# A graph attention layer on one core: the bias scalar summed by GpSimd and one matmul, and another order of the second node group on ScalarE and VectorE

## The edit

Before, ScalarE spreads b1, as columns, over 128 x 256 elements (`repeat_b1`), and TensorE multiplies that with the attention columns in two float32 matmuls and adds b2 in a third (`weigh_b1`), ahead of the transposes of group 1. After, GpSimd multiplies the columns of b1 with those of a1 and a2, adds the two halves and adds b2 on one partition; TensorE sums over the partitions with one float32 matmul against ones (`sum_ab`), behind the transposes of group 1. On ScalarE, root and normalisation of group 1 come ahead of the copy of the spread b1 (`keep_b1`), and the copy of the two scalars (`keep_ba`) comes behind `relu_T(1)`. On VectorE, the second half of the statistics of group 2 comes ahead of `invert(1)`, and the aggregation of group 2 is left behind `normalise(1)`.

```diff
+        ab = sb("ab", [P, 2, KC])
+        ab_sum = sb("ab_sum", [P, 2])
...
 # GpSimd
+            pool.wait_ge(acol_kept, 3)
+            pool.tensor_tensor(ab[:, :, :], acol[:, A1:A2 + 1, :], acol[:, B1, :].unsqueeze(1).broadcast_to([P, 2, KC]),
+                               ALU.mult).then_inc(pool_c, 1)
+            pool.wait_ge(pool_c, 4)
+            pool.tensor_tensor(ab_sum[:, :], ab[:, :, 0], ab[:, :, 1], ALU.add).then_inc(pool_c, 1)
+            pool.wait_ge(pool_c, 5)
+            pool.wait_ge(row_in, 16)
+            pool.tensor_tensor(ab_sum[0:1, 0:1], ab_sum[0:1, 0:1], v_row[0:1, 3 * F:3 * F + 1], ALU.add).then_inc(ab_ready, 1)
...
 # ScalarE
-            def repeat_b1():
-
-                act.wait_ge(acol_kept, 3)
-                act.activation(b1rep[:, :, :], acol[:, B1, :].unsqueeze(2).broadcast_to([P, KC, P]), ACT.Copy)\
-                    .then_inc(acol_kept, 1)
...
             keep_acol()
-            repeat_b1()
             keep_WT()
             act.wait_ge(eps_ready, 1)
             root(0)
             normalise(0)
             keep_wv()
             relu_T(0)
+            root(1)
+            normalise(1)
             keep_b1()
-            root(1)
-            keep_ba()
-            normalise(1)
             root(2)
             relu_T(1)
+            keep_ba()
             normalise(2)
...
 # TensorE
-            def weigh_b1():
-
-                pe.wait_ge(acol_kept, 4)
+            def sum_ab():
+
+                pe.wait_ge(ab_ready, 1)
                 pe.wait_ge(hn_ready, KC)
-                for c in range(KC):
-                    pe.matmul(ps[:, SB, 0:2], b1rep[:, c, :], acol[:, A1:A2 + 1, c], start=c == 0, stop=False)
-                pe.matmul(ps[:, SB, 0:1], ones[0:1, 0:P], v_row[0:1, 3 * F:3 * F + 1], start=False, stop=True).then_inc(ba_ps, 1)
+                pe.matmul(ps[:, SB, 0:2], ones[:, :], ab_sum[:, :], start=True, stop=True).then_inc(ba_ps, 1)
...
             project(0, 0)
-            weigh_b1()
             transposes(1)
+            sum_ab()
             pe.wait_ge(b1_kept, 1)
             project(0, 1)
...
 # VectorE
-            def statistics(g, hf):
+            def statistics(g, hf, aggregated=True):
...
                 if hf == 1:
-                    link(last)
-                    for t in range(GT):
-                        dve.bn_aggr(agg[:, g, t, :], stats[:, g, t, :]).then_inc(agg_ready, 1)
+                    last.then_inc(stats_ready, 1)
+                    if aggregated:
+                        aggregate(g)
+
+            def aggregate(g):
+
+                dve.wait_ge(stats_ready, g + 1)
+                for t in range(GT):
+                    dve.bn_aggr(agg[:, g, t, :], stats[:, g, t, :]).then_inc(agg_ready, 1)
...
             statistics(2, 0)
+            statistics(2, 1, aggregated=False)
             invert(1)
             normalise(1)
-            statistics(2, 1)
+            aggregate(2)
             statistics(3, 0)
```

More of the change, by code:

```diff
@@ L127, in build @@
         diag = over("diag", [P, P], fp32, o_s, KC * P * 4)
-        b1rep = over("b1rep", [P, KC, P], fp32, o_s, (KC + 1) * P * 4 + (3 * F + 8) * 4)
         W1x = over("W1x", [P, KC, HW], fp32, y, 6 * F * 4)
@@ L175, in build @@
         acol_kept = sem("acol_kept")
+        ab_ready = sem("ab_ready")
         b1_ps = sem("b1_ps")
@@ L190, in build @@
         dve_c = sem("dve_c")
+        stats_ready = sem("stats_ready")
         agg_ready = sem("agg_ready")
```

## What the kernel has to compute

```python
h = jnp.maximum(_layernorm(x, axis=-1), 0.0)          # eps 1e-5
h = h @ W1 + b1
e = leaky_relu((h @ a1)[:, None] + (h @ a2)[None, :] + b2, 0.2)
attention = softmax(jnp.where(adj > 0, e, -1e12), axis=1)
return x + elu(attention @ h)
```

## Where the time went without the edit

| | |
|---|---|
| time, median of 3 runs | 424.49 us (424.48 to 424.57) |
| profiled execution, its own time | 424.74 us |
| its span in the trace | 423.0 us |
| busy: PE (TensorE) | 415.9 us, 98% |
| busy: DVE (VectorE) | 374.5 us, 89% |
| busy: ACT (ScalarE) | 309.0 us, 73% |
| busy: POOL (GpSimd) | 24.9 us, 6% |
| first eight of 40 slices (10.6 us each), tenths busy: PE | 8 8 9 9 9 9 9 9 |
| the same, DVE | 4 8 8 7 9 9 9 9 |
| the same, ACT | 4 5 8 9 9 9 9 6 |
| granted TensorE clock, every slice | 9 (90% or more of full speed) |

### Its profile

The page is one execution under the profiler, slowest core; times in us unless marked ns, Lnnn a source line. Parts: engine busy times, 40 slices in busy tenths (PEclk is TensorE's granted clock), DMA queues, the critical chain, the costliest instruction groups (busy, mean ns, idle before and its releaser), DMA issues.

```text
span 423.0 us, 8454 instructions
## 1 busy us (share of the span) xinstructions
PE 415.9 (98%) x3335; PEld 409.7 (97%) x3335; DVE 374.5 (89%) x404; ACT 309.0 (73%) x306; POOL 24.9 (6%) x44
## 2 busy tenths in 40 slices
PE   8899999999999999999999999999999999999996
PEld 7788899999999999999999999999999999999996
DVE  4887999999999399999995699999992999999955
ACT  4589898999983778867664889769574789586622
POOL 1011100000000400000000400000001200000003
PEclk9999999999999999999999999999999999999999
DMA  8950059555556436548388166747478165567302
GB/s 267 390 208 7 2 201 347 200 201 198 198 200 235 164 143 249 207 126 313 116 294 302 42 205 224 256 140 262 147 264 287 57 243 205 194 222 259 116 3 97
DMA packets 22585, 82.40 MB, mean 195 GB/s; under 512 B 1531, under 2 KB 14113, under 8 KB 14242
## 3 DMA queue, kind: packets, MB, share of 16 engines
q1 hardware_dynamic: 22276, 81.81, 54.8%
q10 hardware_dynamic: 286, 0.27, 0.2%
HBM read 77.86 MB, written 4.21 MB: 194 GB/s over the span
## 4 chain that ended last, share of the span: by engine, by line
PE 96%; DVE 2%; ACT 1%; issue 0%; POOL 0%; DVEq 0%; ACTq 0%; POOLq 0%
PE ps L772 53%; PE ps L774 26%; PE ps L653 5%; PE ps L794 2%; PE ps L795 2%; PE ps L796 2%; PE ps L641 2%; PE ps L595 1%; DVE adj_s L880 1%; DVE h_raw L865 0%; ACT hnT L434 0%; PE ps L621 0%; PE ps L612 0%; ACT xn L424 0%; DVE y L1087 0%
## 5 line engine op out<-in xcount | busy, mean ns | idle before, releaser
L774 PE MATMUL ps<-hp_lo,w_hi 128*128 (+1 forms) x936 | 226.8, 282 | 0.0
L772 PE MATMUL ps<-hp_hi,w_hi 128*128 (+1 forms) x936 | 226.7, 282 | 0.0
L880 DVE SCALAR_TENSOR_TENSOR adj_s<-R,p,adj_s 128x1024 f32<-128x1024 f32 x128 | 165.4, 1334 | 24.0 <-ACT adj_s L450 23.8
L772 PEld LDWEIGHTS ps<-hp_hi,w_hi 128*128 128x128 f32 x936 | 176.8, 189 | 0.0
L774 PEld LDWEIGHTS ps<-hp_lo,w_hi 128*128 128x128 f32 x936 | 176.6, 189 | 0.0
L458 ACT ACTIVATE w_hi<-adj_s 128x2048 fp32r<-128x2048 f32 x64 | 122.3, 1912 | 37.5 <-DVE adj_s L880 37.1
L890 DVE SCALAR_TENSOR_TENSOR w_lo<-adj_s,w_hi 128x2048 fp32r<-128x2048 f32 x64 | 146.2, 2285 | 0.0
L450 ACT ACTIVATE adj_s<-adj_s 128x2048 f32<-128x2048 int32 x64 | 122.3, 1911 | 25.6 <-DMA adj_s<-adj_t 25.3
L772 PE MATMUL ps<-hp_hi,w_lo 128*128 (+1 forms) x944 | 123.0, 283 | 0.0
L772 PEld LDWEIGHTS ps<-hp_hi,w_lo 128*128 128x128 f32 x944 | 117.3, 189 | 0.0
L653 PE MATMUL ps<-W1x,hnT 128*128 128x258 f32 x128 | 30.2, 381 | 0.4 <-ACT hnT L434 0.4
(11 more groups left out here) (110 smaller groups left out, 188.1 us busy)
## 6 DMA issues: line engine op xcount, KB each, us to landing
adj_s<-adj_t SPq DMA_DIRECT2D x64, 1024.0 KB, 4.9
x_s<-x SPq DMA_DIRECT2D x7, 512.0 KB, 8.5
o_s<-x SPq DMA_DIRECT2D x3, 1024.0 KB, 8.1
out<-o_s SPq DMA_DIRECT2D x6, 512.0 KB, 6.9
R<-r_rows SPq DMA_DIRECT2D x1, 1536.0 KB, 6.4
adj_s<-x SPq DMA_DIRECT2D x1, 1024.0 KB, 5.5
out<-adj_s SPq DMA_DIRECT2D x8, 128.0 KB, 1.7
x_s<-x SPq DMA_DIRECT2D x2, 256.0 KB, 3.9
```

The lines of the kernel that those rows point to most:

```text
L772: last = pe.matmul(acc, block_w, hh, start=fresh, stop=False)
L774: pe.matmul(acc, block_w, hl, start=False, stop=False)
L880: last = dve.scalar_tensor_tensor(sgn, R[:, ds(ic * CW, CW)], p[:, ds(source(r, c) + s, 1)], sgn, ALU.max, ALU.mult)
```

## Measured

The kernel needs nearly the same time, 0.36% less.

The changed kernel takes 423.05 us (median of 7 runs, 422.88 to 423.25) against 424.57 us of the kernel before (7 runs beside it). The ratio is 0.9964, with a 95% interval of 0.9955 to 0.9973: 1.5 us less, between 1.1 and 1.9 us. The span of the profiled execution is 420.9 us after 423.0 us, 2.1 us less. The trace shows 0.6 us more than the time: 0.25 us of it is an earlier start of the profiled execution, which is no part of the change, and some 0.4 us is a cost outside the span.

What follows compares the result with a forecast made beforehand. TensorE was taken to bound the chain from 15.8 to 41.8 us and the main loop. Transposes 1.8 us earlier, less 0.15 for the added matmul, leave about 1.65: 424.49 - 1.65 = 422.8 us, range 422.3 to 423.9.

Steps and rivals of the forecast that it cites:

- The mechanism: ScalarE, group 1: with the scalars behind its normalisation, the 2.35 us wait goes and TensorE's gain reaches the end, about 1.65 us.
- Scale and shift of group 1 are ready 0.15 us later: VectorE, group 1: 0.74 us of statistics ahead of the inversion mostly fill waiting time; scale and shift come near 11.75 us.
- The transposes start 1.8 us earlier: TensorE, group 1: ScalarE's tiles end near 12.85, TensorE is free at 12.87, transposes start near 12.95 us.
- The new matmul costs 0.15 us: TensorE, behind the transposes of group 1: one added float32 matmul of two instructions likely costs 0.15 us.
- The bound of 0.3 us: TensorE, added float32 matmul: costs at most 0.3 us, judged by the b2 matmul of the old form.
- The full VectorE catches up, and nothing is given back: VectorE, nearly full from 15 to 31 us: its 0.41 us wait at 21.99 lets it catch up; about 1.65 us remains.
- VectorE's first addition of the bias: VectorE, nearly full from 15 to 31 us: gains only about 1.35 us at this operation.
- The strongest opposite: Later preparation: full VectorE and ScalarE's unbroken stretch give most back; only 0.4 us stays, 424.1 us; no separate chance given.
- lying beside the chain: GpSimd's three tiny operations, like the repeated bias on ScalarE, lie beside the chain of waits; no cost was given.

## Afterwards

### Why the prediction was right, and where some of its terms were off

The prediction was 422.8 us, 1.65 us less; the measured time is 423.05 us, 1.52 us less, inside the range of 422.3 to 423.9 us. The mechanism held. The forecast and the time lie 0.13 us apart partly by chance: a gain sized too small and a cost with no term lay in opposite directions.

**The main cause.** ScalarE takes its instructions in the order in which they are written, and before the change its copy of the two attention scalars stood ahead of the normalisation of group 1. It waited 2.35 us there for three small matmuls that TensorE could begin only behind its first projection, and TensorE then waited for ScalarE's normalised tiles: its transposes began 1.9 us after the projection ended. In the kernel before, TensorE's wait stands in the timeline as:

```profile
13.62 1.08 ACT L424 ACTIVATE xn<-x_s,shift,rstd 128x256 f32<-128x256 f32 x2
...
14.75 1.09 PE L641 MATMUL ps<-ident,xn 128*128 128x128 f32 x8 [1.24 <-ACT xn L424]
```

The kernel before with only two calls moved, ScalarE's copy behind its ReLU of group 1 and TensorE's matmuls behind the transposes, took 1.16 us less (interval of the ratio 0.9960 to 0.9981), and with all the new orders and the old matmuls 1.20 us less. That is the larger part of the gain. The smaller part is the cheaper arithmetic, one matmul for three. Without the new orders it shortened the stretch from the first projection to the transposes of group 2 by 0.53 us, from 8.28 to 7.75 us, and left ScalarE waiting 1.82 us for the scalars; with the new orders it shortened that stretch by 0.62 us, from 7.10 to 6.48 us. Of the gain in the stretch, 1.80 us, the measured time kept 1.52 us, because GpSimd's new operations cost some 0.4 us outside the span, as told below. For the same reason the arithmetic without the new orders took only 0.22 us off the time, which its interval (0.9987 to 1.0005) doesn't separate from none.

The Trainium skill, Perfetto Trace Analysis, section "Optimization Strategies", says to work on the engines that block the critical path when the matmul engine idles for others. The trace agrees: TensorE waited 1.24 us in one place for a normalisation whose inputs had been ready for 2 us (from 11.60 to 13.62 us into the span), and that place held most of the gain.

**Scale and shift of group 1 are ready 0.15 us later.** This missed. Counted from the start of the first projection, the shift started 0.06 us earlier than before, at 0.49 us and not 0.55 us. The term itself was near: with VectorE's old order back in the changed kernel the shift started at 0.29 us, so the statistics moved ahead of the inversion cost 0.20 us. What had no term is that ScalarE's root of group 1 now starts ahead of the copy of the spread bias and no longer behind it, 0.25 us ahead of the first projection (10.39 against 10.64 us) where it had started with it (both at 10.89 us). None of it sets the time: with VectorE's old order back, the time was 1.41 us under the kernel before, and the stretch from the first projection to the transposes of group 2 was 0.07 us shorter (6.41 against 6.48 us), so VectorE's part of the change gave nothing that was measured.

**The transposes start 1.8 us earlier.** They start at 12.48 and not at 14.75 us, and 0.25 us of that is the whole execution's earlier start (the first projection at 10.64 and not 10.89). So the step is worth 2.02 us; 0.2 us too little was forecast. I let TensorE begin its transposes behind the listed end of the projection at 12.87. The chain's ends are modelled for TensorE, and the transposes were listed at 12.48, before the chain gives the projection as ended (12.62). The same stood in the kernel before, where the next matmul behind the projection was listed at 12.71 us, 0.16 us ahead of that end. The 0.25 us are no term of the change: over eight kernels the first projection started between 10.64 and 10.95 us, the latest of them in the kernel with only the two calls moved, which has 1.16 us of the gain. With the 1.80 us of the stretch they make up the 2.1 us by which the profiled span fell.

**The new matmul costs 0.15 us.** It cost a little more. From the transposes of group 1 to those of group 2 the kernel before took 4.42 us (14.75 to 19.17) and the changed one 4.64 us (12.48 to 17.12), so the sum between them costs 0.22 us. The bound of 0.3 us held. The three old matmuls cost more in the same place: with them behind the transposes, the stretch from the first projection to the transposes of group 2 was 7.10 us and not 6.48. That is the 0.6 us that the new arithmetic brings with the new orders, and it is 0.5 us without them.

**The full VectorE catches up, and nothing is given back.** This held, and more simply than I had it. Counted from the first projection, VectorE's first addition of the bias came 1.76 us earlier (13.24 less 10.64, and before 15.25 less 10.89) where 1.35 us were forecast, so there was next to nothing to catch up: the later wait of 0.41 us for TensorE stands unchanged, at 19.94 and not 21.99 us. The first products of the main loop stand in the two chains, before and after, as:

```profile
50.38 0.51 PE ps L745 x2
```

```profile
48.33 0.51 PE ps L748 x2
```

From the first projection to them the time was 39.49 us before and 37.69 us after, again 1.80 us, and the rest of the span is the same to 0.1 us (372.6 us). The chain does leave TensorE between the last projection and these products, from 41.78 to 50.38 us, mostly for VectorE (6.1 of 8.6 us); that piece was as long after the change. So what was won at 13 us reached the end of the span in full. The strongest opposite, in which only 0.4 us stays, didn't happen.

**The missing term: 0.4 us outside the span.** By the trace the change was worth 1.80 us, by the time 1.52 us. Between the two stands what GpSimd's three small operations cost, some 0.4 us; the 0.1 us that is left over lies within the interval of the time. A run's own time was 1.74 to 1.87 us over its span in every run of the kernels without them, and 2.11 to 2.23 us over it in every run of those with them. Added to the kernel before with nobody reading their result, they left the span alone and made the time 0.30 us longer (1.0007, interval 0.9998 to 1.0016; the time is not separated from none, the time outside the span is). With the same three operations on VectorE, and all else as in the changed kernel, the kernel took 422.77 us, 1.80 us less than before. I had put GpSimd's work down as lying beside the chain. In the span it does; the cost stands where neither the chain nor any row shows it, and the forecast had no term for it. The additional semaphore and the two small tiles are not it, as the kernel with the operations on VectorE has them too, and GpSimd ran operations of this kind before the change as well (the first at 142.48 us, 4.25 us long). Whether it falls before the first or behind the last instruction, and what makes it, stays open: three operations on GpSimd, their waits and their semaphore counts came together, and no run took them apart.

The Trainium skill, Runtime: NRT & Kernel Launch, section "The ~15µs preamble/postamble breakdown", lists steps that the runtime places around a kernel, among them a barrier that waits until all engines are done. No run here shows whether the 0.4 us falls in one of them.

In sum: 2.02 us for the transposes, less 0.22 us for the matmul, less 0.4 us outside the span gives 1.4 us, and the measured 1.52 us has an interval of 1.1 to 1.9. The forecast of 1.65 us took 0.2 us too little at the first term, and its missing last term took more than that back.

### What to carry to other kernels

Where an engine waits for a value that only later work needs, look at what stands behind that wait in its own order: moving the copy behind the work that TensorE waits for was worth 1.16 us here, and the cheaper arithmetic without the move 0.5 us in the trace, of which 0.2 us reached the time. A shift found at one gap can be followed by one number per stage (first projection, next transposes, first product of the main loop); here it kept its 1.80 us at the last two, and VectorE's 0.41 us wait for TensorE between them moved along unchanged. Compare a run's own time with its span as well: a difference that grows between two kernels is a cost that no row of the trace holds.

### What the runs showed of the hardware that I had not expected

- Three GpSimd operations on at most 128 x 4 elements, 0.2 us each in the timeline, lengthened the time outside the span from about 1.8 to about 2.2 us in four kernels, 34 runs of them against 57 runs without. On VectorE the same three took 0.15 to 0.16 us each and added nothing there.
- The four transposes of W1, the same work in all eight kernels, took 0.65 to 1.12 us (1.05 us in the kernel before, 0.66 us in the changed one), at a granted clock of 1.00 from 5 to 7 us in both of these. The cause stays open. The first projection moved by 0.3 us at most between all of them.
